# A new order of TensorE's work per item in a routed feed-forward kernel with a sign-weight layer

### What does this kernel compute?

```python
...
        expert_ids = jnp.minimum(tid // tokens_per_expert, E - 1)
        out = jnp.zeros_like(hidden_states)
        for e in range(E):
            g = jax.nn.silu(jnp.einsum('bsd,fd->bsf', hidden_states, Wg[e]))
            u = jnp.einsum('bsd,fd->bsf', hidden_states, Wu[e])
            y = jnp.einsum('bsf,df->bsd', g * u, Wd[e])
            out = jnp.where((expert_ids == e)[..., None], y, out)
...
            alpha = jnp.mean(jnp.abs(w), axis=tuple(range(1, w.ndim)), keepdims=True)
            bw = jnp.where(w >= 0, 1.0, -1.0) * alpha
...
    x = x + _L0_xattn_ref(_layernorm(x, axis=-1), itok_BxS_13_99985, ctx_2048, ctx_2048, ctx_2048)
    x = x + _L0_ffn_ref(_layernorm(x, axis=-1), L0_ffn_weight, L0_ffn_bias)
```

### Which lines change?

TensorE's order per item becomes: product 1; the sign product of the tile one behind; all three groups of transposes (next item's input, this item's gate, a second-layer tile); product 2 of the item before. Before, it was product 1, two groups of transposes, product 2, the gate's transposes, the sign product. The second layer's statistics and normalisation move from the end of an item to the start of the next: VectorE begins an item with the residual of two items ago and `stats2`, ScalarE normalises right after the silu, GpSimd makes these constants first. `gT_hi` and `gT_lo` become two buffers each. The loops on TensorE, ScalarE and VectorE take two items per turn, as GpSimd's did. Items 0 to 4 keep their TensorE order. The end is written anew: the last three tiles' sign products go to `ps_m`, `ps_z` and `ps_m` with `ps_gT`, and the last two output tiles lie in `nat`, which is free by then.

```diff
@@ -128,7 +130,8 @@
         h, h2 = sb("h", [P, D]), sb("h2", [P, D])
         hT_hi, hT_lo = sb("hT_hi", [P, D], f32r), sb("hT_lo", [P, D], f32r)
         silu, gu = sb("silu", [P, D]), sb("gu", [P, D])
-        gT_hi, gT_lo = sb("gT_hi", [P, D], f32r), sb("gT_lo", [P, D], f32r)
+        gT_hi = [sb("gT_hi0", [P, D], f32r), sb("gT_hi1", [P, D], f32r)]
+        gT_lo = [sb("gT_lo0", [P, D], f32r), sb("gT_lo1", [P, D], f32r)]
         h2T_hi, h2T_lo = sb("h2T_hi", [P, D], f32r), sb("h2T_lo", [P, D], f32r)
         scaled = sb("scaled", [P, D])
         out_rows = [sb("out_rows0", [P, D]), sb("out_rows1", [P, D])]
...
@@ -217,11 +222,12 @@
         def iterate(eng, body):
 
             for i in range(0, LOOP_FROM):
-                body(i)
-            with eng.Fori(LOOP_FROM, LOOP_TO) as i:
-                body(i)
+                body(i, i % 2)
+            with eng.Fori(LOOP_FROM, LOOP_TO, 2) as i:
+                body(i, 0)
+                body(i + 1, 1)
             for i in range(LOOP_TO, LAST_ITEM):
-                body(i)
+                body(i, i % 2)
 
         block = ctx.enter_context(nc.Block())
 
...
@@ -339,16 +346,17 @@
 
             def body(i, half):
 
+                if has(i - LAG, NT):
+                    constants2(i - LAG)
                 if has(i + 2, NI):
                     constants1(i + 2)
+                if has(i - LAG, NT):
+                    add_bias(i - LAG)
                 if has(i - LAG - 1, NT):
                     finish(i - LAG - 1, half)
                 if fixed(i):
                     for j in range(6 + i * 4, min(NT, 10 + i * 4)):
                         gather(j)
-                if has(i - LAG + 1, NT):
-                    constants2(i - LAG + 1)
-                    add_bias(i - LAG + 1)
 
             for i in range(0, LOOP_FROM):
                 body(i, i % 2)
...
@@ -357,11 +365,13 @@
                 body(i + 1, 1)
             for i in range(LOOP_TO, LAST_ITEM):
                 body(i, i % 2)
+            constants2(LAST_TILE - 2)
+            add_bias(LAST_TILE - 2)
+            constants2(LAST_TILE - 1)
             finish(LAST_TILE - 3, 0)
-            constants2(LAST_TILE - 1)
             constants2(LAST_TILE)
             finish(LAST_TILE - 2, 1)
-            for n, (rows, half) in enumerate(((silu, 0), (h, 1))):
+            for n, (rows, half) in enumerate(((out_14, 0), (out_15, 1))):
                 j = LAST_TILE - 1 + n
                 pool.wait_ge(s_out_last, 1 + 2 * n)
                 waited(pool)
...
@@ -397,24 +407,22 @@
                 at_least(act, s_gT_ps, i + 1)
                 a.activation(hi[:], ps_gT[:], ACT.Copy).then_inc(s_gT_hi, 1)
 
-            def make_h2T_hi(j):
+            def make_h2T_hi(j, hi=h2T_hi):
                 at_least(act, s_h2T_ps, j + 1)
-                at_least(act, s_m, j)
-                a.activation(h2T_hi[:], ps_h2T[:], ACT.Copy).then_inc(s_h2T_hi, 1)
+                at_least(act, s_m, j - 1 if fixed(j) and j >= LAST_TILE - 2 else j)
+                a.activation(hi[:], ps_h2T[:], ACT.Copy).then_inc(s_h2T_hi, 1)
 
             def norm2(j):
                 at_least(act, s_const2, j + 1)
                 at_least(act, s_h2T_ps, j)
                 a.activation(h2[:], tile_of(xs, j), ACT.Identity, bias=nm2[:], scale=rs2[:]).then_inc(s_h2, 1)
 
-            def body(i):
-                if has(i, NI):
-                    make_silu(i)
-                if has(i + 1, NI):
-                    at_least(act, s_hT_ps, i + 2)
-                    a.activation(hT_hi[:], ps_hT[:], ACT.Copy).then_inc(s_hT_hi, 1)
+            def body(i, half):
+                make_silu(i)
                 if has(i - LAG, NT):
-                    make_h2T_hi(i - LAG)
+                    norm2(i - LAG)
+                at_least(act, s_hT_ps, i + 2)
+                a.activation(hT_hi[:], ps_hT[:], ACT.Copy).then_inc(s_hT_hi, 1)
                 if fixed(i) and i in PREPS:
                     prep_hi(PREPS[i])
                 if fixed(i) and i == SIGNS:
...
@@ -422,12 +430,13 @@
                         act.wait_ge(s_sign_ps, k + 1)
                         a.activation(half_sign[:, k], sign_banks[k][:].bitcast(f16)[:, 0:D], ACT.Copy)\
                          .then_inc(s_sign, 1)
-                if has(i + 2, NI):
+                if fixed(i) and i < FULL:
                     norm1(i + 2)
-                if has(i, NI):
-                    make_gT_hi(i, gT_hi)
-                if has(i - LAG + 1, NT) and not (fixed(i) and i == LAST_ITEM - 1):
-                    norm2(i - LAG + 1)
+                make_gT_hi(i, gT_hi[half])
+                if has(i - LAG, NT):
+                    make_h2T_hi(i - LAG)
+                if not (fixed(i) and i < FULL) and has(i + 2, NI):
+                    norm1(i + 2)
                 if fixed(i) and i in (1, 2):
 
                     act.wait_ge(s_nat[WEIGHT], 16)
...
@@ -638,18 +645,18 @@
                 dve.wait_ge(s_h2, j + 1)
                 v.tensor_tensor(tile_of(xs, j), tile_of(xs, j), bias_bc[:], ALU.add).then_inc(s_xb_last, 1)
 
-            def body(i):
-
+            def body(i, half):
+
+                prev_tile = load(dve, item_tile, i - 2, NT - 1) if has(i - 2, NI) else None
                 next_tile = load(dve, item_tile, i + 3, NT - 1) if has(i + 3, NI) else None
-                prev_tile = load(dve, item_tile, i - 1, NT - 1) if has(i - 1, NI) else None
+                if has(i - 2, NI):
+                    residual(i - 2, prev_tile)
+                if has(i - LAG, NT):
+                    stats2(i - LAG)
+                gate(i)
                 if has(i - LAG - 1, NT):
                     scale(i - LAG - 1)
-                if has(i, NI):
-                    gate(i)
-                if has(i + 1, NI):
-                    rest(hT_lo, ps_hT, hT_hi, s_hT_hi, s_hT_lo, i + 1)
-                if has(i - LAG, NT):
-                    rest(h2T_lo, ps_h2T, h2T_hi, s_h2T_hi, s_h2T_lo, i - LAG)
+                rest(hT_lo, ps_hT, hT_hi, s_hT_hi, s_hT_lo, i + 1)
                 if fixed(i) and i in PREPS:
                     prep_lo(PREPS[i])
                 if fixed(i) and i == SIGNS - 1:
...
@@ -659,14 +666,13 @@
                          .then_inc(s_sign16, 1)
                     dve.wait_ge(s_ident, 1)
                     v.tensor_copy(ident16[:], ident[:]).then_inc(s_sign16, 1)
-                if has(i + 3, NI):
+                if fixed(i) and i < FULL:
                     stats1(i + 3, next_tile)
-                if has(i - 1, NI):
-                    residual(i - 1, prev_tile)
-                if has(i - LAG + 1, NT):
-                    stats2(i - LAG + 1)
-                if has(i, NI):
-                    rest(gT_lo, ps_gT, gT_hi, s_gT_hi, s_gT_lo, i)
+                rest(gT_lo[half], ps_gT, gT_hi[half], s_gT_hi, s_gT_lo, i)
+                if has(i - LAG, NT):
+                    rest(h2T_lo, ps_h2T, h2T_hi, s_h2T_hi, s_h2T_lo, i - LAG)
+                if not (fixed(i) and i < FULL) and has(i + 3, NI):
+                    stats1(i + 3, next_tile)
                 if fixed(i) and i == LOOP_FROM - 1:
                     dve.wait_ge(s_rows_rest, 16 * (NT - EARLY))
 
...
@@ -679,32 +685,34 @@
             prep_lo(1)
             stats1(2, load(dve, item_tile, 2, NT - 1))
             iterate(dve, body)
-            tile_17, tile_18 = (load(dve, item_tile, j, NT - 1) for j in (LAST_ITEM - 1, LAST_ITEM))
+            tile_16, tile_17, tile_18 = (load(dve, item_tile, j, NT - 1) for j in range(LAST_ITEM - 2, NI))
+            residual(LAST_ITEM - 2, tile_16)
+            stats2(LAST_TILE - 2)
             gate(LAST_ITEM)
-            scale(LAST_TILE - 3)
-            rest(hT_lo, ps_gT, hT_hi, s_gT_hi, s_gT_lo, LAST_ITEM)
-            rest(h2T_lo, ps_h2T, h2T_hi, s_h2T_hi, s_h2T_lo, LAST_TILE - 2)
             residual(LAST_ITEM - 1, tile_17)
             stats2(LAST_TILE - 1)
+            rest(gT_lo[0], ps_gT, gT_hi[0], s_gT_hi, s_gT_lo, LAST_ITEM)
+            rest(hT_lo, ps_h2T, hT_hi, s_h2T_hi, s_h2T_lo, LAST_TILE - 2)
+            scale(LAST_TILE - 3)
             residual(LAST_ITEM, tile_18, ps_hT)
             stats2(LAST_TILE)
+            rest(h2T_lo, ps_h2T, h2T_hi, s_h2T_hi, s_h2T_lo, LAST_TILE - 1)
             scale(LAST_TILE - 2)
-            rest(h2T_lo, ps_h2T, h2T_hi, s_h2T_hi, s_h2T_lo, LAST_TILE - 1)
             add_bias(LAST_TILE - 1)
+            rest(hT_lo, ps_h2T, hT_hi, s_h2T_hi, s_h2T_lo, LAST_TILE)
             add_bias(LAST_TILE)
-            rest(gT_lo, ps_h2T, gT_hi, s_h2T_hi, s_h2T_lo, LAST_TILE)
-
-
-            scale(LAST_TILE - 1)
+
+            dve.wait_ge(s_m, LAST_TILE)
+            v.tensor_tensor(scaled_14, ps_z[:], alpha2[:], ALU.mult).then_inc(s_scaled, 1)
             dve.wait_ge(s_xb_last, 2)
             dve.wait_ge(s_scaled, LAST_TILE)
-            v.tensor_tensor(silu[:], tile_of(xs, LAST_TILE - 1), scaled[:], ALU.add).then_inc(s_out_last, 1)
-
```

(84 more changed lines are left out.)

### Where does the old version spend its time?

One profiled execution on the slowest core, in us unless ns is written; L12 is line 12 of the kernel. 1 busy time (PEld: TensorE's weight loads), 2 busy tenths in 40 slices (PEclk: granted clock), 3 DMA queues, 4 the chain that ended last, 5 costly groups with the idle time before them and its releaser, 6 DMA issues.

```text
span 198.9 us, 3852 instructions
## 1 busy us (share of the span) xinstructions
PE 178.1 (90%) x923; PEld 144.4 (73%) x924; DVE 121.1 (61%) x257; ACT 82.6 (42%) x145; POOL 117.4 (59%) x217
## 2 busy tenths in 40 slices
PE   0669999999999989999999999999999999999740
PEld 0567988888888867787878787878778787887430
DVE  4976889663755656565666556464656555555860
ACT  3664576393442536344342424252525334141400
POOL 3766676752062667566667675766757577554650
PEclk9999999999999999999999999999999999999996
DMA  5759983540200010101010100101010101101021
GB/s 146 278 129 350 391 280 120 161 109 0 53 2 3 0 53 3 53 0 53 2 53 0 53 12 40 53 0 53 0 53 0 53 3 54 53 0 56 2 105 53
DMA packets 6173, 14.32 MB, mean 72 GB/s; under 512 B 1296, under 2 KB 1296, under 8 KB 6160
## 3 DMA queue, kind: packets, MB, share of 16 engines
q0 software_dynamic: 2560, 8.39, 12.3%
q1 hardware_dynamic: 3600, 5.78, 8.6%
HBM read 9.97 MB, written 4.20 MB: 71 GB/s over the span
## 4 chain that ended last, share of the span: by engine, by line
POOL 26%; issue 20%; PE 12%; ACT 5%; DVE 4%; POOLq 2%; DVEq 0%; ACTq 0%
POOL rs L281 7%; POOL out_rows L314 6%; POOL out_rows_dram L321 5%; ACT h L408 5%; POOL var L278 3%; POOL nm L296 2%; PE ps_y L760 1%; PE ps_y L758 1%; PE ps_y L759 1%; POOL rs_in L288 1%; PE ps_m L789 1%; PE ps_z L760 1%; PE ps_z L759 1%; PE ps_z L758 1%; PE ps_m L790 1%
## 5 line engine op out<-in xcount | busy, mean ns | idle before, releaser
L408 ACT ACTIVATE h<-xs,nm,rs 128x512 f32<-128x512 f32 (+1 forms) x16 | 13.0, 814 | 51.2 <-POOL nm L296 51.2
L758 PE MATMUL ps_z<-ct_hi,hT_hi 128*128 x76 | 30.6, 402 | 0.0
L760 PE MATMUL ps_z<-ct_hi,hT_lo 128*128 x76 | 30.1, 396 | 0.0
L758 PE MATMUL ps_y<-ct_hi,gT_hi 128*128 x72 | 30.0, 417 | 0.0
L759 PE MATMUL ps_z<-ct_lo,hT_hi 128*128 x76 | 30.0, 394 | 0.0
L388 ACT ACTIVATE h<-xs,nm,rs_in 128x512 f32 x19 | 15.6, 820 | 31.3 <-POOL nm L291 31.2
L760 PE MATMUL ps_y<-ct_hi,gT_lo 128*128 x72 | 28.5, 396 | 0.0
L759 PE MATMUL ps_y<-ct_lo,gT_hi 128*128 x72 | 28.4, 394 | 0.0
L304 POOL TENSOR_TENSOR xs<-xs,bias_bc 128x512 f32 (+1 forms) x14 | 18.1, 1291 | 15.9 <-ACT h L408 14.9
L789 PE MATMUL ps_m<-half_sign,h2T_hi 128*128 128x512 f32 x60 | 25.0, 416 | 1.4 <-DVE h2T_lo L600 1.4
L633 DVE TENSOR_TENSOR gu<-ps_z,silu 128x512 f32<-128x512 f32 x19 | 13.1, 692 | 20.3 <-ACT silu L394 20.3
(11 more groups left out here) (166 smaller groups left out, 347.0 us busy)
## 6 DMA issues: line engine op xcount, KB each, us to landing
nat<-in_ctx_w SPq DMA_DIRECT2D x4, 1024.0 KB, 7.5
nat<-in_weight SPq DMA_DIRECT2D x1, 1024.0 KB, 13.4
xs<-in_x,token_of POOLq DMA_INDIRECT x16, 3.8
bias_bc<-in_bias SPq DMA_DIRECT2D x1, 256.0 KB, 12.7
alpha<-alpha_dram SPq DMA_DIRECT2D x1, 256.0 KB, 3.3
out_rows_dram<-out_rows,out_idx POOLq DMA_INDIRECT x14, 2.8
tid<-in_token_ids SPq DMA_DIRECT2D x1, 8.0 KB, 1.6
alpha_dram<-row_abs SPq DMA_DIRECT2D x1, 2.0 KB, 9.8
```

Of the source, the lines that this page charges most:

```text
L408: a.activation(h2[:], tile_of(xs, j), ACT.Identity, bias=nm2[:], scale=rs2[:]).then_inc(s_h2, 1)
L758: t.matmul(ps[:], hi[:, blk], c_hi, start=(k == 0), stop=False)
L760: last = t.matmul(ps[:], lo[:, blk], c_hi, start=False, stop=(k == KD - 1))
```

### How fast was the old version?

| what | value |
|---|---|
| time, median of 3 | 200.65 us (200.48 to 200.79) |
| span of the profiled execution | 198.9 us |
| TensorE busy | 178.1 us, 90% |
| VectorE busy | 121.1 us, 61% |
| ScalarE busy | 82.6 us, 42% |
| GpSimd busy | 117.4 us, 59% |
| chain that ended last, by engine | GpSimd 26%, issue 20%, TensorE 12%, ScalarE 5%, VectorE 4% |
| granted TensorE clock, 50 to 190 us | 1.00 |
| TensorE's waits from 60 us on, for ScalarE's `h2` (shown as `h`), before `ps_h2T` | 3.4 us in 8 waits, the longest 1.0 us |

### What happened to the run time?

Slower: a run takes 3.8% more time than it did.

The changed kernel takes 208.26 us (208.16 to 208.47) where the kernel before took 200.64 us: a ratio of 1.0379, 95% interval 1.0366 to 1.0392. It is slower by 7.6 us. The profiled execution spans 206.7 us, 7.8 us more.

The account below looks back on a forecast made before the run. The prediction took TensorE at full clock to bound the kernel from item 5. Gains of 2.3 us (eight loop items), 1.3 us (item 7) and 0.2 us (items 16 and 17) took 200.65 by 3.8 to 196.8 us, range 194.3 to 199.8.

Parts of the forecast that it names:

- TensorE bounds the kernel: From item 5 on, where the order changes, TensorE was taken to bound the kernel at the full granted clock.
- an item without waits: Item 6 ran without a recorded wait in 8.76 us; loop items took 9.24 us, about 0.5 us of it waiting.
- the chain of the second normalisation: Residual, statistics, GpSimd constants, ScalarE normalisation: 4.83 us; started with the item, the tile should be there in time.
- the size of the loads: Two register loads and the loop branch ahead of VectorE's residual: 1.47 us in the loop, 0.63 us outside.
- the small price: 0.63 us before VectorE's first operation, read outside the loop; unrolling by two was to halve the branches.
- 3.3 us behind it: Estimate for the work behind the chain on the ring: three evictions and the statistics, 3.3 us.
- 8.4 and 9.3: Ring of loads, chain and work behind it: about 8.4 us without the branch, 9.3 us with it.
- 8.95 us: Expected time per loop item after unrolling by two; eight loop items x 0.29 = 2.3 us gained.
- For the start: The kernel's start was forecast to gain nothing.
- The way to the other side: Loads cost 1.47 us in both halves, ring 9.4 us, every item waiting, end near 201.2 us; chance of slower 0.14.
- item 7's gain: Item 7, 10.02 us with a wait in it, was forecast to gain 1.3 us.
- The end: The kernel's end was forecast to gain nothing, as the last tile's chain keeps its length.

### Why was the prediction wrong?

The forecast was 196.8 us, 194.3 to 199.8; the change made the kernel slower, 208.26 us for 200.64. Of the 11.5 us between forecast and result about 5.6 lie in the eight loop items, 4.6 in item 5, where the change begins, and 0.9 from the last item's start to the end; the rest is small.

**The main cause.** The new order starts each item of VectorE with the residual, and in the program two register loads of tile numbers stand ahead of it. In the loop they take 1.49 us of issue, and 1.90 us where the loop's branch comes with them. Little hides them, because the residual begins a chain (second statistics, constants, normalisation, the eviction behind it on ScalarE, VectorE's low parts, the next item's first statistics) that closes on the next item's loads. With that ring the items take 9.4 and 10.0 us in turn, more than the 8.75 us of TensorE's own work, and TensorE waits for it. With the residual and its statistics put back to the end of the item before, so that the loads and the branch stand behind them, the loop items took 8.75 us and the kernel 199.51 us, 8.75 us less; with one load issued a second time in each loop item it took 213.95 us in a single execution, 5.7 us more.

**What was right.** That TensorE bounds the kernel, that an item without waits takes about 8.76 us, that the chain of the second normalisation fits the new order if VectorE starts at once, and that the loads could be in its way. The chain took 4.55 us from the residual to the normalised tile in the changed kernel (4.83 us had been read), and its transposes did not wait once the loads were gone.

**The step that failed: the size of the loads.** The prediction took them as 0.63 us without the branch and 1.47 us with it, and so gave the unrolled half of the loop the small price; they measured 1.49 and 1.90 us. Its figures were idle times of VectorE in the kernel before, and they are not what the loads cost, for two reasons. In that kernel a 0.66 us pass still ran while VectorE's sequencer went on to the loads: in the loop the pass starts at 90.26 us, and the first load is on record from 90.6 us.

```profile
90.26 0.66 DVE L600 TENSOR_TENSOR gT_lo<-ps_gT,gT_hi 128x512 fp32r<-128x512 f32 x1
```

From that pass's start to the next operation at 92.39 us it was 2.13 us. In the changed kernel the operation ahead is a 0.18 us one, and the same stretch is 2.09 us with the branch (140.58 to 142.67 us): nearly the same, and less of it was covered. Outside the loop, too, the two loads showed 1.30 us of idle time in the changed kernel (item 7's residual at 74.86 us), where they had shown 0.62 and 0.63 us. The second reason is smaller: the price of 0.63 us belonged to items outside the loop, and in the loop's half without a branch the 1.30 us become 1.49. So unrolling by two saved about 0.4 us in every second item, not 0.84 us. The Trainium skill ("Advanced Engine Details and Errata", Control Flow Timing) has a branch at about 51 ns and a compare-and-branch at about 108 ns. The trace has the loop's compare-and-branch on VectorE at 50 to 72 ns, less than the page gives, and the measurement decides; the rest of the 0.4 us is the register work around it.

**A slip in the sum.** The prediction's own terms, 4.83 us of chain, 3.3 us behind it and 0.63 or 1.47 us of loads, add to 8.76 and 9.60 us, where it wrote 8.4 and 9.3; the mean of 9.18 us would have said that the loop gains next to nothing on the 9.24 us per item of the kernel before. With the loads at their measured 1.49 and 1.90 us the same terms give 9.62 and 10.03 us, a mean of 9.83; measured was 9.70. The 8.95 us that it expected per item lies between the mean of 8.4 and 9.3, 8.85 us, and 9.03 us with the shorter one held up by TensorE's 8.76; which was meant is not said.

**The entry, which the sum left out.** For the start it had "nothing". The new order begins in item 5, where no sign product exists yet to cover the gate and the chain to the first tile of the second normalisation. The kernel before had an order of its own for items 5 and 6, with half of product 2 ahead of that tile's transposes, and the tile was ready in time (normalised by 57.20 us, transposed from 57.59 us); the change dropped it. TensorE stood for most of 4.4 us, 1.47 us for the gate and 1.12 us for the tile by the recorded waits, and its granted clock then fell, to 0.50 from 61 to 63 us and a mean of 0.83 from 60 to 70 us, where it had been 1.00 before; that is the lower of its two levels, 1.2 GHz for 2.4. Matmuls started 0.42 us apart instead of 0.23 us, and product 2 took 1.4 us longer. In all item 5 lost 4.6 us against the work that it has. The Trainium skill ("TensorE: Matmul & The Clock Gate", Part 1) says that "the default state is throttled, and activity releases the throttle"; the trace agrees, the fall following a stretch in which TensorE mostly stood. With product 2 moved ahead in item 5, the clock stayed at 1.00 in that stretch but only 1.3 us came back, because item 6 then took 2.0 us longer, waiting for the same ring; with the loads moved behind the statistics as well, the move was worth 2.2 us.

**The way to the other side**, the loads at 1.47 us in both halves of the loop, a ring of 9.4 us and an end near 201.2 us, was named and was given a small chance. The mechanism was the right one; its size was too small, by the loads' price in both halves and by the entry. Its 201.2 us does not follow from its terms either: eight items at 9.4 us instead of 9.24 are 1.3 us longer, which with item 7's gain lost gives about 201.9 us.

**The end** was forecast to keep its length and took 28.86 us for 27.97. No run took this apart: it was 28.8 to 28.9 us with the loads behind the statistics too, with and without product 2 first in item 5, so it belongs to neither of the two causes. TensorE's recorded waits there add to 2.0 us, where they were 1.4 us in the kernel before; why is open.

**Without the two faults**, with the residual put back and product 2 first in item 5, the kernel took 197.30 us. That it lies near the forecast is in part luck: the loop gained 4.3 us where 2.3 were forecast, and where nothing was forecast items 5 and 6 lost 1.6 us against the work that they have and the end 0.85 us.

### What carries over to other kernels?

Before an operation is made the first of an item, look at what the program puts in front of it: register loads, address arithmetic and the loop's branch are in no engine's busy time, and on a ring they count in full but for what the operation ahead of them covers. An idle time read from a trace is the cost that was left uncovered in that place; to price the same instructions elsewhere, measure from the start of the operation ahead of them. And when a new order leans on one stage's work to cover another's chain, look at the first item, where the covering work isn't there yet.

### What did the runs show of the hardware?

From the start of a 0.18 us operation ahead of them to the start of the next one, two register loads from a table in SBUF took VectorE 1.67 us in the loop, 2.09 us with the loop's branch, and 1.49 us outside it. One load is on record with 0.30 us, and the next started 0.70 us after it; a third load added 0.63 and 0.87 us to the issue time. The loads overlap with the operation ahead of them: two loads and the branch showed 1.47 us of idle time behind a 0.66 us pass and 1.90 us behind a 0.18 us operation, and the first load was on record while the pass still ran.

When TensorE had stood for most of 4.4 us, its granted clock was 0.50 from 61 to 63 us; with product 2 first in item 5, which spared it most of that stand, it stayed at 1.00.
